# Attention opening on eight cores: image 0's phi doubled by TensorE instead of by a DMA, and a new order of the first four tiles

**Profiler page.** How to read it: one execution, slowest core, us unless ns; L and a number is a source line. 1 busy time by engine, 2 the same in 40 slices (tenths; PEclk the granted TensorE clock), 3 DMA queues, 4 the chain that set the end, 5 groups by cost and what they waited for, 6 DMA issues and landing times.

```text
span 345.0 us, 4916 instructions; the slowest of 8 cores (339.3 to 345.0 us)
## 1 busy us (share of the span) xinstructions
PE 260.4 (75%) x1521; PEld 212.6 (62%) x1521; DVE 271.9 (79%) x580; ACT 188.6 (55%) x473; POOL 182.0 (53%) x183
## 2 busy tenths in 40 slices
PE   2969999999999999999999998951212741318465
PEld 1557988999898998889998875341111321104344
DVE  0679999899998999999998567779995665746864
ACT  1458799877898768868887552020222242222353
POOL 4353257432475322334343023787878787778770
PEclk9999999999999999999999999975555785556988
DMA  7384010000100001000000054656555556555561
GB/s 191 120 245 157 2 36 0 0 3 2 36 0 2 0 3 35 2 0 2 1 3 0 2 198 149 179 152 191 159 167 166 174 156 200 164 172 167 167 211 55
DMA packets 10193, 31.64 MB, mean 92 GB/s; under 512 B 1735, under 2 KB 2680, under 8 KB 10168
## 3 DMA queue, kind: packets, MB, share of 16 engines
q0 software_dynamic: 6480, 21.24, 21.0%
q1 hardware_dynamic: 3688, 10.10, 9.7%
HBM read 27.02 MB, written 3.13 MB: 87 GB/s over the span
## 4 chain that ended last, share of the span: by engine, by line
PE 45%; POOL 25%; DVE 10%; issue 10%; ACT 5%; DMA 4%; POOLq 0%; SPq 0%; DVEq 0%; ACTq 0%
POOL patch L1243 25%; PE ps L532 15%; PE ps L473 9%; PE ps L465 9%; DVE e_lo L980 2%; PE ps L402 2%; DMA x_own<-in_x 2%; PE ps L415 2%; PE ps L590 2%; DVE nmax L962 2%; PE ps L417 1%; PE ps L416 1%; ACT e_sb L760 1%; PE ps L445 1%; DMA patch<-patch_table,idx 1%
## 5 line engine op out<-in xcount | busy, mean ns | idle before, releaser
L1243 POOL DMA_INDIRECT patch<-patch_table,idx x81 | 100.2, 1237 | 33.6 <-issue 24.4
L1198 POOL TENSOR_SCALAR a_sb<-e_sb,rden 128x640 f32<-128x640 f32 x72 | 57.7, 802 | 93.4 <-DVE rden L970 93.3
L772 ACT ACTIVATE e_hi<-ps 128x256 fp32r<-128x256 f32 (+1 forms) x144 | 60.3, 437 | 24.9 <-PE ps L473 21.4
L980 DVE TENSOR_TENSOR e_lo<-ps,e_hi 128x256 fp32r<-128x256 f32 (+1 forms) x144 | 65.7, 481 | 6.4 <-ACT e_hi L772 4.5
L640 PE MATMUL ps<-w,samp 128*128 128x128 f32 x81 | 21.7, 393 | 61.5 <-DVE samp L1165 60.4
L473 PE MATMUL ps<-w,a_sb 128*128 128x128 f32 x360 | 67.3, 273 | 0.5 <-DVE e_lo L980 0.4
L1152 DVE TENSOR_TENSOR patch<-patch,wts 128x512 f32<-128x512 f32 (+2 forms) x29 | 39.2, 1352 | 26.4 <-DMA patch<-patch_table,idx 26.2
L640 PEld LDWEIGHTS ps<-w,samp 128*128 128x128 f32 x81 | 13.1, 193 | 71.0 <-DVE samp L1165 67.5
L760 ACT ACTIVATE e_sb<-ps,nmax 128x576 f32<-128x576 f32 x72 | 53.1, 738 | 5.7 <-DVE nmax L962 5.5
L843 ACT ACTIVATE patch<-patch,wts 128x128 f32<-128x128 f32 x64 | 20.4, 390 | 65.4 <-DMA patch<-patch_table,idx 65.4
L465 PE MATMUL ps<-phi,theta 128*128 128x288 f32 x288 | 52.9, 306 | 3.3 <-DMA phi<-phi 2.2
(11 more groups left out here) (101 smaller groups left out, 372.6 us busy)
## 6 DMA issues: line engine op xcount, KB each, us to landing
x_rest<-in_x SPq DMA_DIRECT2D x6, 576.0 KB, 8.5
patch<-patch_table,idx POOLq DMA_INDIRECT x81, 3.7
phi<-phi SPq DMA_DIRECT2D x4, 288.0 KB, 3.0
patch_table<-stage SPq DMA_DIRECT2D x3, 384.0 KB, 2.5
patch_table<-stage SPq DMA_DIRECT2D x2, 512.0 KB, 2.7
x_own<-in_x SPq DMA_DIRECT2D x1, 576.0 KB, 7.5
wd<-in_w_conv SPq DMA_DIRECT2D x1, 576.0 KB, 9.7
x_own<-in_x SPq DMA_DIRECT2D x1, 384.0 KB, 6.0
```

What stands on the lines that cost most here:

```text
L772: act.activation(e_hi[:, u % 2, k0:k1, span], ps[:, turned_bank(n, part), 0:(k1 - k0) * CH].rearrange("p (k n) -> p k n", n=CH), ACT.Copy) ...
L980: dve.tensor_tensor(e_lo[:, u % 2, k0:k1, span], ps[:, turned_bank(n, part), 0:(k1 - k0) * CH].rearrange("p (k n) -> p k n", n=CH), e_hi[: ...
L1198: pool.tensor_scalar(a_sb[:, n % 4, :].rearrange("p (h m) -> p h m", h=2), with_twin(e_sb[:, n % 4, :]), rden[:, n % 4:n % 4 + 1], 0.0, AL ...
L1243: pool.indirect_dma_start(patch[:, n % NCH, k].rearrange("p j o -> p (j o)"), None, patches, bass.IndirectOffsetOnAxis(ap=idx[:, n * KK + ...
```

**Timings so far.**

- time, median of 3 runs: 347.8 us (347.73 to 348.72)
- the profiled execution: 346.83 us, span 345.0 us on its slowest core
- spans of the 8 cores: 339.3 to 345.0 us
- mean granted TensorE clock of that core: 0.880
- busy share of the span: TensorE 75%, weight load 62%, VectorE 79%, ScalarE 55%, GpSimd 53%

**Computes.**

```python
# x: (4, 128, 48, 48); Ci = 64
g_x     = maxpool2x2(conv1x1(x, Wg, bg)).reshape(B, Ci, -1)      # 576 values per image
phi_x   = maxpool2x2(conv1x1(x, Wp, bp)).reshape(B, Ci, -1)      # 576 keys
theta_x = conv1x1(x, Wt, bt).reshape(B, Ci, -1)                  # 2304 queries
f = einsum('bcn,bcm->bnm', theta_x, phi_x)
a = softmax(f, axis=-1)
y = einsum('bnm,bcm->bcn', a, g_x)
W_y = batchnorm_train(conv1x1(y, Ww, bw), gamma, beta)           # statistics over all images
x1  = W_y + x                                                    # then the deformable convolution
```

**Patch.** For image 0, phi and its bias stay in pg; the bias is added by VectorE to the first five units' columns and by ScalarE to the last unit's. TensorE multiplies pg's phi rows by two identities side by side (`pair`), which puts phi on all 128 partitions of two PSUM banks; ScalarE and VectorE split it from there, and the DMA for image 0 is gone. Images 1 to 3 keep theirs. gw's second part goes to bank 7 for image 0, and its high copy (the second copy on ScalarE) stands ahead of the exponential of tile 2. The scores of tiles 0 and 1 start between theta's units; the scores of tile 3 come after tile 0's turned blocks, and its row maximum after tile 0's low parts. The high parts of x's units 10 and 11 come after tile 0's high parts, and their low parts follow the normalized rows of tiles 0 and 1.

```diff
@@ SyncE
-            double_phi(0)
+            sp.wait_ge(phi_split, 2)
@@ TensorE
+            def double_phi():
+                pe.wait_ge(pair_ready, 1)
+                pe.wait_ge(bias_first, 1)
+                pe.wait_ge(pg_ready, 1)
+                for h in range(2):
+                    mm = pe.matmul(doubled_phi()[:, h], pair[:, :], pg[0:CI, 0, h * MH:(h + 1) * MH], start=True, stop=True)
+                mm.then_inc(phi_doubled, 1)
...
-            for u in range(UPI):
-                project_theta(u)
+            project_theta(0)
+            project_theta(1)
+            double_phi()
+            project_theta(2)
+            project_theta(3)
+            scores(0)
+            project_theta(4)
+            project_theta(5)
+            scores(1)
             project_out(0, 0)
-            pe.wait_ge(theta_ready, UPI)
-            pe.wait_ge(phi_ready[0], 16)
-            scores(0)
-            scores(1)
+            scores(2)
             project_out(0, 1)
-            scores(2)
             for n in range(TILES):
-                if n + 3 < TILES:
+                if 0 < n < TILES - 3:
                     scores(n + 3)
...
+                if n == 0:
+                    scores(3)
                 project_beside(n)
@@ ScalarE
+                if b == 0:
+                    act.wait_ge(phi_doubled, 1)
+                    act.activation(phi_halves(0, 0), doubled_phi(), ACT.Copy).then_inc(phi_split, 1)
+                    return
...
+            def last_bias():
+                m0 = (UPI - 1) * (UN // 4)
+                act.wait_ge(pooled, UPI)
+                act.activation(pg[:, 0, m0:M], pg[:, 0, m0:M], ACT.Identity, bias=par[:, P_BPG:P_BPG + 1])\
+                    .then_inc(pg_ready, 1)
...
-            for u in range(UPI, UPI + UPI // 2):
-                high_x(u)
-            theta_high_part(0)
-            phi_high(0)
-            for u in range(1, UPI):
-                theta_high_part(u)
-            gw_high_part(0, 0)
-            for u in range(UPI + UPI // 2, 2 * UPI):
-                high_x(u)
-            act.wait_ge(pad_zeroed, 2)
-            exp(0)
-            exp(1)
-            gw_high_part(0, 1)
+            high_x(6)
+            high_x(7)
+            theta_high_part(0)
+            last_bias()
+            theta_high_part(1)
+            high_x(8)
+            phi_high(0)
+            theta_high_part(2)
+            theta_high_part(3)
+            high_x(9)
+            theta_high_part(4)
+            exp(0)
+            theta_high_part(5)
+            gw_high_part(0, 0)
+            exp(1)
+            gw_high_part(0, 1)
+            exp(2)
+            act.wait_ge(pad_zeroed, 2)
             for n in range(TILES):
-                if n + 2 < TILES:
+                if 0 < n < TILES - 2:
                     exp(n + 2)
...
                 high_parts(n)
+                if n == 0:
+                    high_x(10)
+                    high_x(11)
@@ VectorE
             for u in range(UPI):
                 pool(u)
-            add_bias(0)
+                if u == UPI - 2:
+                    add_first_bias()
             theta_low(0)
+            theta_low(1)
             phi_low(0)
-            for u in range(1, UPI):
-                theta_low(u)
-            gw_low_part(0, 0)
+            theta_low(2)
             row_max(0)
+            theta_low(3)
+            theta_low(4)
+            invert(0)
             row_max(1)
-            invert(0)
+            theta_low(5)
+            gw_low_part(0, 0)
             invert(1)
+            row_max(2)
             gw_low_part(0, 1)
-            row_max(2)
+            invert(2)
             for n in range(TILES):
-                if n:
-                    low_parts(n - 1)
+                if n == 0:
+                    continue
+                low_parts(n - 1)
+                if n == 1:
+                    row_max(3)
@@ GpSimd
+            pool.tensor_copy(pair[:, :].rearrange("p (h o) -> p h o", h=2),
+                             ident[0:CI, 0:CI].unsqueeze(1).to_broadcast([CI, 2, CI])).then_inc(pair_ready, 1)
...
-            for u in range(UPI, 2 * UPI):
+            for u in range(UPI, 2 * UPI - 2):
                 low_x(u)
             for n in range(TILES):
                 normalize(n)
+                if n < 2:
+                    low_x(2 * UPI - 2 + n)
```

More of the change, by code:

```diff
@@ L139, in deformable_nonlocal @@
         unused = sb("unused", [C, 3])
+        pair = sb("pair", [CI, C])
         with ExitStack() as att:
@@ L209, in deformable_nonlocal @@
         pooled = sem("pooled")
+        bias_first = sem("bias_first")
         pg_ready = sem("pg_ready")
         phi_split = sem("phi_split")
+        pair_ready = sem("pair_ready")
+        phi_doubled = sem("phi_doubled")
         phi_ready = [sem(f"phi_ready{b}") for b in range(B)]
@@ L263, in x_of, with side, gw_products @@
             return src[:, at:at + UN]
-        def side(cols):
-            return ps[:, SIDE_BANK, 0:cols]
+        def side(cols, bank=SIDE_BANK):
+            return ps[:, bank, 0:cols]
+        def gw_products(b, i):
+            k0, k1 = KEY_PARTS[i]
+            return side((k1 - k0) * C, Y_BANK if (b, i) == (0, 1) else SIDE_BANK)
         def projected(u):
@@ L340, in col_bank, with phi_halves, doubled_phi @@
             return (COL_BANK if n < CHUNKS - 1 else LAST_COL_BANK)[i]
+        def phi_halves(b, part):
+            return phi[:, b, part, :].rearrange("p (h m) -> p h m", h=2)
+        def doubled_phi():
+            return ps[:, SIDE_BANK:SIDE_BANK + 2, 0:MH]
         def with_twin(weights):
@@ L406, in project_phi_g @@
                 else:
-                    pe.wait_ge(gw_ready, len(KEY_PARTS) * (u // UPI))
+                    pe.wait_ge(gw_ready, 1 if u == UPI else len(KEY_PARTS) * (u // UPI))
                 pe.wait_ge(w_low, 2)
@@ L438, in project_out @@
                         pe.wait_ge(theta_ready, UPI * (b + 1))
-                else:
+                    else:
+                        pe.wait_ge(phi_split, 2)
+                elif b:
                     pe.wait_ge(gw_ready, len(KEY_PARTS) * b + i)
@@ L442, in project_out @@
                 for k in range(k0, k1):
-                    at = side((k1 - k0) * C)[:, (k - k0) * C:(k - k0 + 1) * C]
+                    at = gw_products(b, i)[:, (k - k0) * C:(k - k0 + 1) * C]
                     if k < FULL:
@@ L478, in scores @@
             def scores(n):
-                if n % TPI == 0:
+                if n == 0:
+                    pe.wait_ge(phi_split, 2)
+                if n < TPI:
+                    pe.wait_ge(theta_ready, 2 * (n + 1) if n < 2 else n // NCH + 1)
+                elif n % TPI == 0:
                     pe.wait_ge(phi_ready[n // TPI], 16)
@@ L495, in bank_left @@
                         return
+                if n == 0:
+                    pe.wait_ge(theta_ready, UPI)
                 if turned_bank(n, part) == SIDE_BANK:
@@ L711, in gw_high_part @@
                 act.wait_ge(gw_done, len(KEY_PARTS) * b + i + 1)
-                act.activation(gw_hi[:, b, k0:k1, :], side((k1 - k0) * C).rearrange("p (k o) -> p k o", o=C), ACT.Copy)\
+                act.activation(gw_hi[:, b, k0:k1, :], gw_products(b, i).rearrange("p (k o) -> p k o", o=C), ACT.Copy)\
                     .then_inc(gw_high, 1)
             def phi_high(b):
+                if b == 0:
+                    act.wait_ge(phi_doubled, 1)
+                    act.activation(phi_halves(0, 0), doubled_phi(), ACT.Copy).then_inc(phi_split, 1)
+                    return
                 act.wait_ge(pg_ready, b + 1)
@@ L903, in pool, with add_first_bias @@
                     .then_inc(pooled, 1)
+            def add_first_bias():
+                m0 = (UPI - 1) * (UN // 4)
+                dve.wait_ge(pooled, UPI - 1)
+                dve.tensor_scalar(pg[:, 0, 0:m0], pg[:, 0, 0:m0], par[:, P_BPG:P_BPG + 1], None, ALU.add)\
+                    .then_inc(bias_first, 1)
             def add_bias(b):
@@ L919, in gw_low_part @@
                 full = min(k1, FULL)
-                products = side((k1 - k0) * C)
+                products = gw_products(b, i)
                 dve.wait_ge(gw_high, len(KEY_PARTS) * b + i + 1)
@@ L932, in phi_low @@
                 dve.wait_ge(phi_split, 2 * b + 1)
+                if b == 0:
+                    dve.tensor_tensor(phi_halves(0, 1), doubled_phi(), phi_halves(0, 0).bitcast(F32), ALU.subtract)\
+                        .then_inc(phi_split, 1)
+                    return
                 dve.tensor_tensor(phi[0:CI, b, 1, :], pg[0:CI, b, :], phi[0:CI, b, 0, :].bitcast(F32), ALU.subtract)\
```

**After the run.** New time over old: 1.0065, so slower.

| | before | after |
|---|---|---|
| median of all timed runs | 347.68 us | 349.78 us |
| ratio after to before | | 1.0065, 95% interval 1.0036 to 1.0094 |
| the profiled execution: spans of the 8 cores | 339.3 to 345.0 us | 342.7 to 348.0 us |

The ratio comes from the undisturbed executions alone. It makes the kernel slower by 2.3 us (0.0065 x 347.7), between 1.3 and 3.3 us.

What follows compares the result with a forecast made beforehand. The prediction took TensorE to bound the loop (busy 152.18 of 155 us). Of 2.3 us gained in the opening, 0.2 to 0.5 us survives, carried unchanged from 347.68 us to 347.3 us, between 346.2 and 348.4 us.

Steps and rivals of the forecast that it cites:

- The doubling by TensorE brings tile 0's scores forward by 2.3 us: Opening, before the loop: TensorE doubling phi instead of the DMA brings phi to 18.2 us, tile 0's scores 2.3 us earlier.
- The sum: Opening: last pooling at 14.38, bias near 15.4, two matmuls 1.0, high part 0.74, low part 0.75, waits 0.3: phi at 18.2.
- Almost none of it reaches the loop, because gw and theta fill the room: Between first scores and full loop: moved theta units and gw parts fill the room, so little of 2.3 us arrives.
- 0.2 to 0.5 us of a shift survives: At the loop's start: after tile 3's later exponential eats gain again, the loop is reached 0.2 to 0.5 us earlier.
- The way to slower, a late exponential of tile 3 worth 1 us: Opening: later exponential of tile 3 delays tile 1's low parts onward by 1 us, to about 349.0 us; chance 0.10.
- The shift is carried unchanged to the end: Loop over tiles: the 0.2 to 0.5 us shift passes unchanged, with TensorE busy 152.18 of 155 us.

**Why the prediction was wrong.**

The main cause of the measured outcome, 0.65% slower, is neither the doubling of phi by TensorE nor the new order of the first tiles but the length of TensorE's instruction stream. The changed kernel has 26 more TensorE instructions, 18 of them waits that were mostly satisfied long before. With 26 empty waits put at the start of the old kernel and nothing else changed, it was slower by 0.89% (0.52 to 1.27). With 26 redundant waits left out of the changed kernel, it was 0.09% slower than the old one (-0.16 to +0.34). In between stands a 16 KB packet of instruction fetch. In the old kernel it goes while the gathers (the indirect reads of the patch table) already run; with the longer stream it goes as the patch table's last store ends, about 180 us after the change acts. That store then takes 4.23 us to land on core 0 and not 2.34, and the first gather, which needs the whole table, starts 18.2 us after the start of the last unit's statistics (mean of 8 cores) and not 16.9. The traces name no engine for the packet; that it carries TensorE's instructions follows from its moving when nothing but TensorE's waits was changed.

The Trainium skill, in "Advanced Engine Details and Errata", section ISA Cache, says that a cache line of instructions is 16 KB and holds 256 of them. The packets here are 16,384 bytes, which agrees; 26 instructions are then a tenth of a line. The Trainium skill's page "DMA: Bandwidth & Descriptors", section "Why a DMA increments its semaphore by 16 and not by 1", says that each DMA engine of a transfer counts for itself and only the full count means that all has landed. The trace agrees: on core 0 of the changed kernel 15 of the store's 16 completions came by 210.74 us, and the last one, at 212.47, set the landing. The late packet behind it started at 211.37 us, as the instruction packet (210.46 to 211.39) ended. This timing suggests that the two shared one of the 16 DMA engines; the trace doesn't name the engine of a packet, so that is not shown. That the store is late with the longer stream and isn't with the short one is.

Point by point:

- *The doubling by TensorE brings tile 0's scores forward by 2.3 us.* Right for the slowest core, too large for the rest. On the slowest core of each kernel, tile 0's scores came 6.73 us after the end of the projection of phi and g before and 4.44 us after, 2.3 us earlier. The mean of the 8 cores went from 6.29 to 4.71, 1.6 us. The sum started from the core that had waited longest (the others: 6.09 to 6.54). And it left out VectorE's bias of the first five units, which stands in front of the last unit's pooling: on the slowest core it took 0.69 us and cost nothing, as ScalarE's bias came behind theta's first unit anyway, but on core 0 it took 1.15 us, ScalarE waited 0.38 us for the pooling, and tile 0's scores came after 4.89 us.
- *Almost none of it reaches the loop, because gw and theta fill the room.* This held once the order was sound: with the low parts of x moved behind the normalized rows of tiles 2 and 3, the first weighing (the first matmul of gw with turned rows) came 0.1 to 0.2 us earlier than in the old kernel, on the mean of 8 cores.
- *0.2 to 0.5 us of a shift survives.* Wrong for the kernel as changed: the first weighing came 1.26 us later (20.47 against 19.21). The step that failed is that tile 1's normalized rows were in effect taken to come when their reciprocal was ready; GpSimd has no place in the sum. In its program a low part of x stood ahead of them, and that waited for a high part that ScalarE made only after tile 0's high parts. On the slowest core GpSimd idled 4.00 us, tile 1's rows began at 27.66 us with the reciprocal there at 23.9, and TensorE waited 1.96 us. The scores of tile 4 still came at 25.86 us (26.1 forecast), those of tile 5 only at 29.64 (28.7 forecast).
- *The way to slower, a late exponential of tile 3 worth 1 us.* The exponential came at 27.48 us, near the 27.4 forecast, but the chain of waits didn't go through it. Its side, slower, is the one that came true, with a time near the measured one, by other mechanisms: that was luck.
- *The shift is carried unchanged to the end.* The step that failed for the time as a whole. The loop did carry it (from the first weighing to the start of the last statistics: 161.0 us before and 161.1 after, mean of 8 cores), but the stretch behind it, to the first gather, was taken as fixed, and it grew by 1.36 us. The sum had no term for the 26 instructions that the change adds to TensorE's stream.

By the traces the two losses are 1.26 + 1.36 = 2.6 us, against 2.3 us measured. The timed runs don't split in the same way. Moving the low parts later took the ratio only from 1.0065 to 1.0051, and with the short stream from 1.0009 to 1.0002, each pair with intervals that overlap. With the short stream alone the first weighing still came 1.31 us later than in the old kernel, but the kernel was slower by only 0.3 us (-0.6 to 1.2). The empty waits in the old kernel cost 3.1 us (1.8 to 4.4), with 1.4 us of it in the first gather. So what the opening's loss is worth in time, and what else the longer stream costs, stays open; that the longer stream costs time is clear of noise.

**What to carry to other kernels.**

Adding waits or instructions to one engine can move its later instruction fetches: 26 more moved the one here by some 4 us against the store that it met. When a kernel that should have gained is slower, look in the DMA queues for instruction packets beside short transfers that something waits for, and test by empty waits in the old kernel. When work is put between other work in an engine's program, follow what it waits for on every engine, also on the one with much idle time (GpSimd was busy 53% here). And don't repeat waits that an earlier one covers: 15 of the 18 added were of no use.

**What the runs showed that was not expected.**

TensorE's wait of 2 us cost more on some cores than on others. On cores 0, 1, 2 and 4 of the changed kernel the granted clock fell to 0.50 (the level of 1.2 GHz, of 2.4) 0.4 to 1.0 us after that wait had ended, and the first weighing came 21.0 to 21.5 us after the projection; on the other four cores it stayed at 1.00, and it came after 19.7 to 19.9 us. Core 0 by stretch (TensorE's busy time is second, the granted clock third from the end):

```profile
26.00:28.00 2.00, 0.77 (x6) 0.78 (x7) 1.36 (x4) 1.13 (x3) 2.00 (x3) 1.00 1.08 339
28.00:29.00 1.00, 1.00 (x6) 1.00 (x6) 0.87 (x2) 1.00 (x3) 1.00 (x3) 0.58 0.87 263
29.00:30.00 1.00, 1.00 (x6) 0.98 (x6) 0.87 (x3) 0.24 (x2) 0.69 (x1) 0.50 0.65 242
30.00:31.00 1.00, 1.00 (x6) 1.00 (x5) 0.96 (x3) 0.61 (x2) 0.37 (x1) 0.50 0.07 21
31.00:32.00 1.00, 1.00 (x7) 1.00 (x6) 0.70 (x2) 0.99 (x3) 0.43 (x1) 0.72 0.07 16
```

The wait was 1.95 to 1.96 us long on all eight. From its end, the start of tile 1's turned blocks, to the first weighing it was 6.4 to 6.8 us where the clock fell and 5.5 to 5.6 us where it didn't, so the lower clock cost about 1.0 us. The remaining 0.4 us of the difference was there before: on these four cores VectorE's bias took 1.02 to 1.27 us, and on the others 0.47 to 0.90. In both kernels with the low parts later the clock was 1.00 on all cores from 27 to 33 us.

The fetch did not hit all cores alike either: in the changed kernel the stretch from the last statistics to the first gather was 18.6 to 18.8 us on five cores and 17.4 on three, against 16.8 to 17.0 in the old one. On those three the store took 2.90 to 2.91 us to land: the instruction packet started only as the store's last packets ended.
